# Four PSUM banks for the maxima of an attention, with its two turnings moved into the probabilities' banks

## The diff under test

The banks are given out as four for maxima scores, three for probability scores, pieces and both turnings, and one for the sums over the values. The order of the turns in the three banks is written down as a list for the 16 steps of a batch, with turns only where a bank is used; it has 80 entries, and one turn is left out at step 8, so that the round of 81 closes on three banks. A writer waits for whoever had the bank last. VectorE divides the sums at the start of the fourth step of a group, ahead of that step's reductions, where it did so after them.

```diff
-    NBANK, NPB = 3, 3
+    NBANK, NPB = 4, 3
...
-        O, X = NBANK + NPB, NBANK + NPB + 1
+        O = NBANK + NPB
...
-        def turn(g, x):
-            return (STEPS * g + x) % NBANK
+        def turn(x):
+            return x % NBANK
...
-        def p_bank(s, j):
-            return NBANK + ((HG + 1) * s + j) % NPB
+        TURNED, PIECE = HG, HG + 1
+        MAXIMA_AT, SUMS_AT, LEFT_OUT = 1, 2, 8
+        PE_PIECES = (0, 1, 2, 3, 7, 8, 9, 14)
+
+        def piece_at(s):
+            return (s - 3 * CT, 1) if s >= 3 * CT else (s + CT, 2)
+
+        TURNS = [(s, place) for s in range(ROUND) for place in range(HG + 2)
+                 if place < HG or place == TURNED and s % CT in (MAXIMA_AT, SUMS_AT)
+                 or place == PIECE and piece_at(s)[0] in PE_PIECES]
+        assert (len(TURNS) + 1) % NPB == 0
+
+        def p_bank(s, place):
+            return NBANK + (TURNS.index((s, place)) + (s >= LEFT_OUT)) % NPB
...
-                at_least(pe, max_done, STEPS * k + before(g, x))
-                pe.matmul(ps[:, turn(g, x), :], qs[g][0:KS, j, b * P:(b + 1) * P], ks[g][0:KS, j, :],
+                at_least(pe, max_done, STEPS * k + x - NBANK + 1)
+                pe.matmul(ps[:, turn(x), :], qs[g][0:KS, j, b * P:(b + 1) * P], ks[g][0:KS, j, :],
                           start=True, stop=True).then_inc(s_done, 1)
...
+            def bank_free(n, s, place):
+                ends = isinstance(n, int)
+                for step, other in turns_before(s, place):
+                    if other < HG:
+                        group = NB * n + step // CT - LAG_T // CT
+                        if not ends or 0 <= group < GROUPS:
+                            pe.wait_ge(p_done, STEPS * group + HG * (step % CT) + other + 1)
+                            return
+                    elif other == TURNED and step % CT == MAXIMA_AT:
+                        group = NB * n + step // CT - 1
+                        if not ends or 0 <= group < GROUPS:
+                            pe.wait_ge(mT_out, group + 1)
+                            return
+                    elif other == TURNED:
+                        group = NB * n + step // CT - 3
+                        if not ends or 0 <= group < GROUPS:
+                            pe.wait_ge(att_done, group + 1)
+                            return
+                    else:
+                        q, back = piece_at(step % ROUND)
+                        batch = n - back - (step < 0)
+                        if not ends or 0 <= batch < B:
+                            piece_read(q, batch)
+                            return
...
-            def maxima_rows(k, g):
+            def maxima_rows(k, g, n, s):
                 pe.wait_ge(cut, 5 * k + 5)
-                at_least(pe, att_done, k - 2)
+                bank_free(n, s, TURNED)
...
-            def sums_rows(k, g):
+            def sums_rows(k, g, n, s):
                 pe.wait_ge(ot_out, k + 1)
-                pe.wait_ge(mT_out, min(k + 3, GROUPS) if isinstance(k, int) else k + 3)
-                at_least(pe, att_done, k)
+                bank_free(n, s, TURNED)
...
             def part(k, n, w, live, done):
                 for b in range(CT):
+                    if b == SUMS_AT + 1 and live[3]:
+                        divided(k - 3, n + (w - 3) // NB, (w - 3) % NB, CT * w + SUMS_AT)
                     for q, batch in piece(CT * w + b, n, done):
...
                         if live[0]:
                             maximum(k, w, b, j)
-                    if b == CT - 1 and live[3]:
-                        divided(k - 3, n + (w - 3) // NB, (w - 3) % NB)
```

More of the change, by code:

```diff
@@ L1451, in lagged, with turns_before @@
             return -((b - lag) // CT), (b - lag) % CT
-        def turn(g, x):
-            return (STEPS * g + x) % NBANK
-        def before(g, x):
-            return 0 if g == 0 and x < STEPS * NB % NBANK else x - NBANK + 1
+        def turn(x):
+            return x % NBANK
         ROUND = CT * NB
-        def p_bank(s, j):
-            return NBANK + ((HG + 1) * s + j) % NPB
-        def bank_of(q):
[L1471 to L1479, removed]
+        TURNED, PIECE = HG, HG + 1
[9 more added lines that the diff above has]
+            return NBANK + (TURNS.index((s, place)) + (s >= LEFT_OUT)) % NPB
+        def bank_of(q):
+            return p_bank((q + 3 * CT) % ROUND, PIECE)
+        def turns_before(s, place):
+            at = TURNS.index((s, place))
+            for back in range(1, 4 * NPB + 1):
+                step, other = TURNS[(at - back) % len(TURNS)]
+                if p_bank(step, other) == p_bank(s, place):
+                    yield step - ROUND * (at < back), other
         def piece(s, n, done):
@@ L1703, in probability_scores, with piece_read @@
-            def probability_scores(k, g, b, j, s, n, done):
+            def piece_read(q, b):
+                if q in (0, 1):
+                    pe.wait_ge(aT_out, 2 * b + q + 1)
+                elif q in (2, 3):
+                    pe.wait_ge(x_done, 2 * b + q - 1)
+                elif q in (7, 8):
+                    pe.wait_ge(hT_out, 2 * b + q - 6)
+                elif q == 9:
+                    pe.wait_ge(lg_done, b + 1)
+                elif q == 14:
+                    pe.wait_ge(pos_used, 2 * b + 2)
@@ L1704, in probability_scores @@
+            def probability_scores(k, g, b, j, s, n):
                 if b == 0 and j == 0:
@@ L1707, in probability_scores @@
                     pe.wait_ge(mT_spread, 16 * (k + 1))
[L1708 to L1713, removed]
+                bank_free(n, s, j)
                 pe.matmul(ps[:, p_bank(s, j), :], ks[g][0:KS + MR, j, b * P:(b + 1) * P], qs[g][0:KS + MR, j, :],
@@ L1729, in times_v @@
                     last.then_inc(pv_done, 1)
-            def maxima_rows(k, g):
+            def maxima_rows(k, g, n, s):
                 pe.wait_ge(cut, 5 * k + 5)
-                at_least(pe, att_done, k - 2)
+                bank_free(n, s, TURNED)
                 for t in range(CT):
-                    last = pe.transpose(ps[KS:KS + MR, X, 0:S // 2].bitcast(BF16)[:, t * P:(t + 1) * P],
+                    last = pe.transpose(ps[KS:KS + MR, p_bank(s, TURNED), 0:S // 2].bitcast(BF16)[:, t * P:(t + 1) * P],
                                         n3[g % 2][:, HG * t:HG * (t + 1), :].rearrange("p j c -> p (j c)"),
@@ L1739, in maxima_rows @@
                 last.then_inc(mT_done, 1)
-            def sums_rows(k, g):
+            def sums_rows(k, g, n, s):
                 pe.wait_ge(ot_out, k + 1)
-                pe.wait_ge(mT_out, min(k + 3, GROUPS) if isinstance(k, int) else k + 3)
-                at_least(pe, att_done, k)
+                bank_free(n, s, TURNED)
                 for t in range(CT):
-                    last = pe.transpose(ps[:, X, t * P:(t + 1) * P], ot[g % 2][:, t * P:(t + 1) * P], m.ident[:, :])
+                    last = pe.transpose(ps[:, p_bank(s, TURNED), t * P:(t + 1) * P], ot[g % 2][:, t * P:(t + 1) * P], m.ident[:, :])
                 last.then_inc(oT_done, 1)
-            PE_PIECES = (0, 1, 2, 3, 7, 8, 9, 14)
             def att_turned(b, h):
@@ L1805, in part @@
                         if live[back]:
-                            probability_scores(k - back, (w - back) % NB, tb, j, CT * w + b, n, done)
+                            probability_scores(k - back, (w - back) % NB, tb, j, CT * w + b, n)
                     back, ob = lagged(b, LAG_O)
@@ L1809, in part @@
                         times_v(k - back, n + (w - back) // NB, (w - back) % NB, ob)
[L1810 to L1813, removed]
+                    if b == MAXIMA_AT and live[1]:
+                        maxima_rows(k - 1, (w - 1) % NB, n, CT * w + b)
+                    if b == SUMS_AT and live[3]:
+                        sums_rows(k - 3, (w - 3) % NB, n, CT * w + b)
                     for q, batch in piece(CT * w + b, n, done):
                         if q in PE_PIECES:
-                            back, tb = lagged(b, LAG_T)
-                            piece_bank_free(CT * w + b, n, k - back, tb, live[back], done)
+                            bank_free(n, CT * w + b, PIECE)
                         if q in (0, 1):
@@ L1832, in _, with maxima_parts_out @@
         def _(act):
-            def maxima_parts_out(k):
+            def maxima_parts_out(k, w):
                 act.wait_ge(mT_done, k + 1)
                 at_least(act, mT_spread, 16 * k)
-                act.activation(mT[KS:KS + MR, :], ps[KS:KS + MR, X, 0:S // 2].bitcast(BF16), ACT.Copy).then_inc(mT_out, 1)
+                act.activation(mT[KS:KS + MR, :], ps[KS:KS + MR, p_bank(CT * w + MAXIMA_AT, TURNED), 0:S // 2].bitcast(BF16), ACT.Copy).then_inc(mT_out, 1)
             def probability(k, b, j, s):
@@ L1880, in part @@
                         sums_out(k - 3, (w - 3) % NB)
-                    if b == 2 and live[1]:
-                        maxima_parts_out(k - 1)
+                    if b == MAXIMA_AT + 1 and live[1]:
```

(7 more changed lines are left out.)

## The program it belongs to

```python
def _L1_xattn_ref(xq, xk, xv, Wq, bq, Wk, bk, Wv, bv, Wo):
    B, N, _ = xq.shape
    M = xk.shape[1]
    scale = HEAD_DIM ** (-0.5)
    q = (xq @ Wq.T + bq).reshape(B, N, HEADS, HEAD_DIM).transpose(0, 2, 1, 3)
    k = (xk @ Wk.T + bk).reshape(B, M, HEADS, HEAD_DIM).transpose(0, 2, 1, 3)
    v = (xv @ Wv.T + bv).reshape(B, M, HEADS, HEAD_DIM).transpose(0, 2, 1, 3)
    scores = jnp.einsum('bhnd,bhmd->bhnm', q, k) * scale
    weights = jax.nn.softmax(scores, axis=-1)
    out = jnp.einsum('bhnm,bhmd->bhnd', weights, v)
    out = out.transpose(0, 2, 1, 3).reshape(B, N, EMBED)
    return out @ Wo.T
...
x = x + jnp.tanh(g_xattn[1]) * _L1_xattn_ref(_layernorm(x, axis=-1), ctx_1024, ctx_1024, L1_xattn_Wq, L1_xattn_bq, L1_xattn_Wk, L1_xattn_bk, L1_xattn_Wv, L1_xattn_bv, L1_xattn_Wo)
x = x + jnp.tanh(g_ffn[1]) * _L1_ffn_ref(_layernorm(x, axis=-1), L1_ffn_Wg, L1_ffn_W1, L1_ffn_W2, L1_ffn_W3)
```

## Where the time went without the edit

| what | us |
|---|---|
| median of 3 runs (1889.66 to 1892.60) | 1892.34 |
| the profiled execution's own time | 1895.45 |
| its span in the trace | 1893.5 |
| TensorE busy, matmuls (86% of the span) | 1621.7 |
| VectorE busy (49%) | 935.4 |
| ScalarE busy (36%) | 682.0 |
| maxima scores, L1671: 512 matmuls of 399 ns | 203.1 |
| their reductions, L1916: 512 of 683 ns | 317.4 |
| probability scores, L1714: 512 matmuls of 383 ns | 193.9 |
| their exponentials, L1843: 512 of 603 ns | 269.6 |
| times the values, L1723: 1024 matmuls | 136.4 |

### One profiled run, no edit

How to read it: one execution, slowest core, us unless ns; L and a number is a source line. 1 busy time by engine, 2 the same in 40 slices (tenths; PEclk the granted TensorE clock), 3 DMA queues, 4 the chain that set the end, 5 groups by cost and what they waited for, 6 DMA issues and landing times. The chain is left out here.

```text
span 1893.5 us, 28365 instructions
## 1 busy us (share of the span) xinstructions
PE 1621.7 (86%) x7445; PEld 972.9 (51%) x7446; DVE 935.4 (49%) x2261; ACT 682.0 (36%) x1411; POOL 497.8 (26%) x575
## 2 busy tenths in 40 slices
PE   7998549677774875999999999839999999999998
PEld 4666436455542441333333333326666666666665
DVE  3655786600004777888887878433222222222222
ACT  2221111033332451776666666602222222222222
POOL 0001110177771112001122112242323232323232
PEclk9998559788856995999999999959999999999999
DMA  4002430077755998455554455221212121212121
GB/s 139 24 32 90 162 105 8 15 154 157 159 122 151 308 297 213 87 128 126 137 138 125 123 135 139 92 87 21 35 29 35 29 35 29 35 29 35 29 35 27
DMA packets 167615, 182.52 MB, mean 96 GB/s; under 512 B 30977, under 2 KB 143393, under 8 KB 166401
## 3 DMA queue, kind: packets, MB, share of 16 engines
q1 hardware_dynamic: 140642, 147.78, 27.6%
q0 software_dynamic: 25920, 33.60, 10.7%
q10 hardware_dynamic: 992, 0.40, 0.1%
HBM read 113.97 MB, written 66.13 MB: 95 GB/s over the span
## 5 line engine op out<-in xcount | busy, mean ns | idle before, releaser
L2251 PE MATMUL d_ps<-W,d_xT 128*128 x1136 | 369.6, 469 | 1.2 <-ACT d_xT L2303 1.2
L1916 DVE TENSOR_REDUCE t_nm<-t_ps 128x1 f32<-128x512 f32 x512 | 317.4, 683 | 33.5 <-PE t_ps L1671 31.4
L1843 ACT ACTIVATE t_pr<-t_ps 128x512 f32<-128x512 f32 x512 | 269.6, 603 | 123.7 <-PE t_ps L1714 122.4
L2342 DVE SCALAR_TENSOR_TENSOR d_a<-d_th,d_ps 128x352 f32<-128x352 f32 x142 | 74.1, 522 | 437.1 <-ACT d_th L2312 333.1
L2251 PEld LDWEIGHTS d_ps<-W,d_xT 128*128 128x128 f32 x1136 | 206.4, 192 | 116.2 <-issue 27.2
L1671 PE MATMUL t_ps<-W 96*128 96x512 bf16 x512 | 203.1, 399 | 48.1 <-DVE t_nm L1916 24.6
L2290 PE MATMUL d_ps<-W,d_bT 128*128 (+1 forms) x852 | 209.6, 388 | 0.7 <-DVE d_bT L2358 0.7
L1714 PE MATMUL t_ps<-W 108*128 108x512 bf16 x512 | 193.9, 383 | 4.8 <-DVE f_x L1942 1.8
L2290 PEld LDWEIGHTS d_ps<-W,d_bT 128*128 128x128 f32 (+1 forms) x852 | 150.6, 190 | 39.2 <-issue 24.5
L2205 POOL DMA_INDIRECT d_xg<-rows,d_idx x71 | 69.9, 984 | 380.7 <-DMA d_idx<-slots 309.2
L1723 PE MATMUL t_ps<-t_pr,t_va 128*32 128x512 f32 x1024 | 136.4, 605 | 0.1
(11 more groups left out here) (239 smaller groups left out, 2323.7 us busy)
## 6 DMA issues: line engine op xcount, KB each, us to landing
e_w<-in_w SPq DMA_DIRECT2D x128, 128.0 KB, 2.8
qk<-p_part SPq DMA_DIRECT2D x96, 128.0 KB, 3.3
W<-qk SPq DMA_DIRECT2D x64, 192.0 KB, 3.6
acc<-b_zero SPq DMA_DIRECT2D x8, 1024.0 KB, 10.6
p_acc<-acc SPq DMA_DIRECT2D x16, 512.0 KB, 5.9
v_heads<-p_v SPq DMA_DIRECT2D x8, 1024.0 KB, 5.3
W<-qk SPq DMA_DIRECT2D x64, 128.0 KB, 3.9
t_va<-v_heads SPq DMA_DIRECT2D x32, 256.0 KB, 4.7
```

The costliest lines, as they stand in the source:

```text
L1843: act.activation(pr[:, x % NPR, :], ps[:, p_bank(s, j), :], ACT.Exp, scale=float(HD) ** -0.5)\
L1916: dve.tensor_reduce(nm[u][:, x:x + 1], ps[:, turn(g, x), :], AX.X, ALU.max, negate=True)\
L2251: last = pe.matmul(ps[:, HB + 2 * half + w, 0:HH], xT[u][:, d, :], m.W[:, bass.ds(off + ((w * DT + d) * H2 + half * HH), HH)], start=(d == ...
L2342: dve.scalar_tensor_tensor(a[:, half, :], th[:, half, :], 1.0, ps[:, HB + 2 * half, 0:HH], ALU.add, ALU.mult)\
```

## A guess before measuring

The prediction took TensorE to set the pace of the second attention (busy 93.94 of 100 us). Its terms, 16 + 4 - 3 = 17 us off 1892, gave 1875 us, with 1863 to 1889 eight times in ten.

## Timing with the edit

Change in run time: -1.0%.

The changed kernel took 1870.78 us (median of 4 runs, 1869.06 to 1876.06) against 1891.00 us for the kernel before beside it: 20.2 us less, ratio 0.9899, 95% interval 0.9874 to 0.9924. The profiled execution took 1876.06 us, its span 1874.2 us.

What follows compares the result with a forecast made beforehand.

Steps and rivals of the forecast that it cites:

- The main cause: Second attention: TensorE waits for a maxima bank on VectorE's reduction, 21.3 us in 39 waits; a fourth bank saves 16 us.
- the burst: Second attention: TensorE issues a maxima score every 0.44 us, while VectorE takes 2.48 us for four reductions, 0.62 each.
- The slack of the fourth bank: At TensorE's maxima scores: 0.62 us more per wait, against waits averaging 0.55 us; about three quarters go, 16 us.
- The 4 us set down for waits hidden in the modelled matmul time: Second attention, TensorE: waits shorter than the modelled matmul time, not listed in the view, add perhaps 4 us of gain.
- The price of the shared bank: Turned sums hold a probabilities' bank until VectorE divides, stalling probability scores where VectorE is behind: 3 us over 32 groups.
- The rival: VectorE late at division: 32 groups each stall 0.8 us or more, 26 us lost against 20 gained, 1898 us; slower: 0.08.

## Review

### Why the prediction was right

**The main cause was named: the fourth maxima bank.** The change forecast to take 17 us off took 20.2 us off (1891.0 to 1870.8 us, ratio 0.9899, interval 0.9874 to 0.9924). The whole change with three maxima banks in place of four took 1895.5 us, 0.21% more than the kernel before beside it (interval 0.04 to 0.39%), so the fourth bank is worth all of the gain, and the rest of the change none. In that kernel TensorE waited 23.6 us in 40 waits for the reductions of the maxima, as the kernel before did (21.3 us in 39 waits); with the fourth bank this wait left the list.

**The mechanism was the burst behind a late VectorE; the burst alone makes no wait.** The prediction argued that TensorE issues four maxima scores 0.44 us apart, that VectorE reduces them at 0.62 us each, that with three banks the fourth score waits for the first reduction, and that VectorE's other work comes on top. In the trace of the kernel before all 39 listed waits do stand at a step's fourth score. But in the step whose first score starts at 1004.33 us and whose reductions start at 1004.75, the fourth score comes 1.31 us after the first, without a wait:

```profile
1005.42 0.38 PE L1714 MATMUL t_ps<-W 108*128 108x512 bf16 x1
1005.64 0.38 PE L1671 MATMUL t_ps<-W 96*128 96x512 bf16 x1
```

From 760 us on, VectorE began the reductions within 0.7 us of the first score in 74 of 117 steps, and there the fourth score came 1.31 to 1.39 us after the first. In the other 43 steps it began later, and the fourth score came after 1.61 to 2.84 us. So what was said to come on top, VectorE's other work, is what turns the burst into a wait. With four banks VectorE began later than 0.7 us in 77 of 118 steps, and no maxima score is in the list of waits.

Two runs bear the dependence out from either side: another bank takes the wait away with reductions as long as before (682 ns), and reductions cut to half their keys (422 ns in place of 683) take it away with three banks, 21.3 to 2.9 us, in 1866.7 us. The second of them also lightens VectorE, which then began later than 0.7 us in 30 of 116 steps, so it does not tell the length of a reduction from VectorE's load. No other engine was saturated in the kernel before (VectorE 83 of 100 us), which fits that a buffer was enough.

**The slack of the fourth bank was mis-sized.** The prediction gave it 0.62 us, one reduction, set that against waits of 0.55 us on average, and counted on three quarters of the 21.3 us, 16 us. All of the listed wait went, though 11 of the 39 waits were longer than 0.62 us, up to 1.4 us. By the code a score waits for the reduction that is as many scores back as there are banks. With three banks that is, for the fourth score, the first reduction of its own step; with four it is the last one of the step before. The fourth score starts 1.31 us into its step, and four reductions take 2.48 us. So by an estimate from the steps' lengths in the changed kernel, first score to first score (2.84 us the shortest, 3.33 us the median), VectorE may begin 1.7 to 2.2 us behind the first score before the fourth score of the next step waits. With three banks it may begin about 0.6 us behind it (1.31 us less a reduction of 0.68).

The 4 us set down for waits hidden in the modelled matmul time were too few as well. One score follows another after 0.22 us; counted from start to start beyond that, from 760 to 1240 us, scores came 28.8 us late for the reductions before and 3.6 us after. So 25.2 us went where 20 were forecast.

**The price of the shared bank was about twice the 3 us charged.** The turned sums hold a probabilities' bank until VectorE has divided them, and the list has 3.8 us in 10 waits for that, 0.5 us at the longest. From start to start 16 probability scores came 6.6 us late for it. The prediction named the third probability score of the following step as the one that needs the bank; that is so in two of a batch's four groups, while in the other two a piece takes a turn in between and the second score needs it. The other waits between scores fell by 3.8 us, which the prediction did not count. Together, 25.2 - 6.6 + 3.8 makes 22.4 us, as much as the attention became shorter in the profile (22.5 us). That the forecast of 17 us came near the 20.2 us measured is in part luck: a gain and a price, both too small, made up for some of each other.

**The rival named the right danger, and the place of the division decides it.** It said that VectorE, behind at the division, could stall each of 32 groups on the sums' bank and end at 1898 us. With the division moved behind the step's pieces and two reductions, and all else as in the changed kernel, TensorE waited for it 56.8 us in 31 waits and the kernel took 1962.6 us. So the earlier division, which alone in the kernel before brought nothing (1895.4 us, ratio 1.0022), is what makes the sharing cheap. Behind all four reductions, where the kernel before had it, it could not go: the fourth score stands behind the score that waits for the division in TensorE's list, and its reduction would stand ahead of the division in VectorE's, so that each would wait for the other. That was argued from the lists and not tried.

**What stays open.** Both kernels with three maxima banks and the earlier division, one with the sums' bank shared and one without, are 0.21 to 0.22% (some 3 us) slower than the kernel before. VectorE idles 22.4 us ahead of the reciprocal in both, waiting for the turned sums, against 4.0 us before; and scores came 34.0 and 32.3 us late for the reductions from start to start, against 28.8 us. That fits an earlier division that makes VectorE late for the fourth step's reductions; no run sets it apart from other causes.

### What to carry to other kernels

Where a burst of n products feeds a reader that sometimes comes late, and neither engine is saturated over the step, count the banks against the burst. With n banks the last product of a burst waits only for a read of the burst before, and the reader catches up in the work that follows; with n - 1 it waits for the first read of its own burst, and every late start of the reader beyond that little slack is a stall. Look at a step in which the reader is on time before blaming the burst itself.

A bank for this can come from a buffer that is used once a group, if its contents can take a turn in another ring. Then the reader that frees it should stand early in its engine's list: first in its step it cost 3.8 us of listed waits here, and behind the step's pieces and two reductions 56.8 us. Before spending a bank, shorten the reader in a trial: if the time falls as far as hoped, the wait hangs on that reader, though the trial lightens the reader's engine too.

### What the runs showed of the hardware

With the division moved back, a stall of 2.32 us in an otherwise dense stretch cost more than itself: the granted clock fell to the lower of its two levels (1.2 GHz) for most of the 4 us behind it. By the estimate from the mean granted clock (0.90 to 0.98 over four stretches of 100 us) this makes up most of the step from 53 us of added waits to 88 us of added time. It did not follow every such stall: after one of 2.22 us the granted clock stayed at 1.00. The changed kernel, with waits of at most 0.5 us on the shared bank, and the kernel before, with waits of at most 1.4 us on the maxima banks, kept a granted clock of 1.00 from 760 to 1160 us.

The reduction of a PSUM bank did not halve with its columns: 683 ns for 512 and 422 ns for 256, which makes about 1.02 ns a column and 160 ns besides; one behind the other, four of 512 take 2.48 us, 0.62 each. The Trainium skill, "VectorE: DVE Perf Modes", section "The TRN2 errata — SBUF-src ops pay a fixed extra latency per instruction", has 120 cycles plus one for each element at 0.96 GHz for a PSUM source, which by an estimate is 658 and 392 ns; the slope agrees, and the measured durations are 25 to 30 ns longer.
